# Gating of the last attended rows, statistics and turns of the third unit, and the first residual put in another order

**Profiler page.** One profiled execution on the slowest core, in us unless ns is written; L12 is line 12 of the kernel. 1 busy time (PEld: TensorE's weight loads), 2 busy tenths in 40 slices (PEclk: granted clock), 3 DMA queues, 4 the chain that ended last, 5 costly groups with the idle time before them and its releaser, 6 DMA issues.

```text
span 555.2 us, 14084 instructions
## 1 busy us (share of the span) xinstructions
PE 516.2 (93%) x5104; PEld 437.2 (79%) x5104; DVE 439.1 (79%) x1051; ACT 376.0 (68%) x596; POOL 290.0 (52%) x268
## 2 busy tenths in 40 slices
PE   3897999899999979998995999999999999999997
PEld 3665777778787867877774789999998989999996
DVE  5668798979898997888686587788788888888762
ACT  2448587858788786878475466767776666767750
POOL 3105243654746434453646556766676666766643
PEclk9989899999999999999798899999999999999999
DMA  8713095534435260452313312122221122122112
GB/s 218 194 41 89 2 295 145 154 87 128 108 103 133 55 183 3 112 128 77 87 47 98 86 39 85 65 72 86 85 85 58 65 85 85 56 78 86 39 40 76
DMA packets 52199, 52.14 MB, mean 94 GB/s; under 512 B 3609, under 2 KB 51377, under 8 KB 52153
## 3 DMA queue, kind: packets, MB, share of 16 engines
q1 hardware_dynamic: 50344, 50.58, 31.5%
q10 hardware_dynamic: 1808, 0.95, 0.7%
HBM read 34.72 MB, written 16.79 MB: 93 GB/s over the span
## 4 chain that ended last, share of the span: by engine, by line
PE 61%; DVE 17%; issue 7%; DMA 6%; ACT 3%; POOL 3%; SPq 2%; DVEq 0%; POOLq 0%; ACTq 0%
PE bank L950 18%; PE bank L978 18%; PE bank L686 3%; DVE row_max L1307 3%; PE bank L636 3%; DVE row_sum L1322 3%; PE bank L576 3%; PE bank L578 2%; PE bank L577 2%; DVE prob L1313 2%; PE bank L929 2%; PE bank L650 2%; DMA x_pair<-x_between 2%; DVE x_n L1358 1%; PE bank L699 1%
## 5 line engine op out<-in xcount | busy, mean ns | idle before, releaser
L978 PE MATMUL bank<-signs,act_hi 128*128 128x256 f32 x512 | 121.0, 278 | 1.5 <-DVE attn_tmp L1697 1.1
L1238 ACT ACTIVATE bank<-bank,ffn_small 128x512 f32<-128x512 f32 x128 | 95.3, 754 | 37.4 <-PE bank L950 37.4
L978 PE MATMUL bank<-signs,act_lo 128*128 128x256 f32 x512 | 120.6, 278 | 0.0
L1689 DVE TENSOR_TENSOR act_lo<-bank,act_hi 128x512 fp32r<-128x512 f32 x128 | 86.8, 689 | 32.4 <-ACT bank L1238 30.3
L978 PEld LDWEIGHTS bank<-signs,act_hi 128*128 128x128 f32 x512 | 96.4, 188 | 4.7 <-DVE act_lo L1689 2.1
L978 PEld LDWEIGHTS bank<-signs,act_lo 128*128 128x128 f32 x512 | 96.2, 188 | 2.5
L1236 ACT ACTIVATE act_hi<-bank,ffn_small 128x512 fp32r<-128x512 f32 x68 | 53.4, 785 | 43.4 <-PE bank L950 43.4
L1954 POOL TENSOR_TENSOR y<-y,y_tmp 128x256 f32<-128x256 f32 x64 | 47.4, 741 | 31.4 <-DVE y_tmp L1708 31.0
L1687 DVE CAST act_hi<-bank 128x512 fp32r<-128x512 f32 x60 | 41.0, 684 | 21.8 <-ACT bank L1238 21.8
L950 PE MATMUL bank<-h_hi,signs 128*128 128x512 f32 x128 | 52.6, 411 | 0.0
L950 PE MATMUL bank<-f_h_hi,signs 128*128 128x512 f32 x128 | 52.2, 408 | 0.0
(11 more groups left out here) (195 smaller groups left out, 1259.7 us busy)
## 6 DMA issues: line engine op xcount, KB each, us to landing
x_pair<-x_between SPq DMA_DIRECT2D x16, 512.0 KB, 3.9
out<-y SPq DMA_DIRECT2D x15, 512.0 KB, 3.0
x_pair<-in_x SPq DMA_DIRECT2D x24, 256.0 KB, 3.9
x_win<-in_x SPq DMA_DIRECT2D x16, 256.0 KB, 4.1
x_between<-x_win SPq DMA_DIRECT2D x16, 256.0 KB
x_rest<-in_x SPq DMA_DIRECT2D x8, 256.0 KB
x_between<-x_rest SPq DMA_DIRECT2D x8, 256.0 KB
f_gate_now<-gates_between SPq DMA_DIRECT2D x16, 128.0 KB, 3.7
```

What stands on the lines that cost most here:

```text
L978: done = nc.tensor.matmul(result[t % 2][:, 0:E], a[par][:, f, t * P:(t + 1) * P], w2_sign[:, f, :], start=f == 0 and a is act_hi, stop=f = ...
L1238: nc.scalar.activation(bank, bank, ACT.Gelu, scale=alpha1[:, f:f + 1], bias=bias1[:, f:f + 1]).then_inc(gelu_done, 1)
L1689: nc.vector.tensor_tensor(act_lo[par][:, f, :], bank, act_hi[par][:, f, :].bitcast(F32), ALU.subtract).then_inc(act_lo_ready, 1)
```

**Timings so far.**

| | before |
|---|---|
| median of 3 runs | 551.92 us |
| profiled execution, its own time | 557.19 us |
| its span | 555.2 us |
| TensorE / VectorE / ScalarE / GpSimd busy | 93% / 79% / 68% / 52% |
| chain that ended last, by engine | PE 61%, DVE 17%, issue 7%, DMA 6% |
| stretch 300 to 316 us: PE busy, granted clock | 10.63 of 16.00 us, 0.79 |
| stretch 316 to 332 us: PE busy, granted clock | 16.00 of 16.00 us, 1.00 |

**Reference program.**

```python
mod = (silu(c) @ wmod).reshape(8, 6, 1, 256); sa, ca, ga, sb, cb, gb = mod[:, 0..5]
ga, gb = sign(g) * max(|g|, 0.25) of each
h = layernorm(x) * (1 + ca) + sa                  # x: (8, 1024, 256) float32
x = x + ga * attention(h)                         # windows of 64 rows at stride 128, and one global token
h = layernorm(x) * (1 + cb) + sb
x = x + gb * (gelu(h @ bw1.T + b1) @ bw2.T + b2)  # bw = mean|w| * sign(w), 256 -> 1024 -> 256
```

**Change tried.** On VectorE the statistics of the third unit (number 2) move from unit 0, chunk 5, to unit 1, chunk 1, behind both gates of the attended rows; the gates come in unit 0, chunk 6, and unit 1, chunk 0, ahead of the low part. On TensorE the second attended product moves from the end of unit 0 behind the first up product of unit 1. The turns of the third unit, their modulation and low parts go from chunks 3 and 4 to 4 and 5 of unit 1. On GpSimd the residual of unit 0 moves from chunk 0 to chunk 5, behind the low parts of unit 1. The gate rows of the first two units are loaded ahead of the store of the window rows of the batch before the last.

```diff
--- before.py
+++ after.py
@@ -146,6 +146,12 @@
     if isinstance(v, int) and (v < 2 or v >= UNITS - 2):
         return (1, 3, 4 * (NB - 2) // 2, 2 * (NB - 1))[v if v < 2 else v - UNITS + 4]
     return v + 3 - 6 * par
+
+
+def turned_at(v):
+
+
+    return (4, 5) if isinstance(v, int) and v == 1 else (3, 4)
 
 
 def batch_at(v, par, it):
@@ -512,6 +518,9 @@
                     load_x_ln(b + 3, 0)
                 if isinstance(b, int) and b == 0:
                     load_ffn_weights()
+                if isinstance(b, int) and b == last:
+                    for v in range(2):
+                        load_unit_gate(v, batch_at(v, v, 0))
                 if known_from(b, 1):
                     store_win(b - 1, 1 - par)
 
@@ -560,8 +569,6 @@
 
             batches(sp, iteration)
             iteration(last, last_par)
-            for v in range(2):
-                load_unit_gate(v, batch_at(v, v, 0))
             over_units(sp, unit_iteration)
             sp.wait_ge(y_stored[0], 16 * UNITS // 2)
             sp.wait_ge(y_stored[1], 16 * (UNITS // 2 + 1))
@@ -994,8 +1001,6 @@
                     global_out()
                 if f == 6:
                     attended_out(0)
-                if f == 7:
-                    attended_out(1)
 
             def unit_iteration(v, par, it):
                 cur, prev, nxt = known_below(v, UNITS), known_from(v, 1), known_below(v, UNITS - 1)
@@ -1004,10 +1009,12 @@
                         up(v, par, f)
                     if isinstance(v, int) and v == 0:
                         attention_left(f)
+                    if isinstance(v, int) and v == 1 and f == 0:
+                        attended_out(1)
                     if f in DOWN_AT and prev:
                         down(v - 1, 1 - par, DOWN_AT.index(f))
-                    if f in (3, 4) and nxt:
-                        turn_unit(v + 1, f - 3)
+                    if f in turned_at(v) and nxt:
+                        turn_unit(v + 1, f - turned_at(v)[0])
 
             pe.wait_ge(silu_ready, 1)
             modulations(((SA, 0), (CA, 1)), mod_loaded, mod_full)
@@ -1246,8 +1253,8 @@
                         copy_turned(last, 3)
                     if isinstance(v, int) and v == 0 and f == 2:
                         take_last_inverse()
-                    if f in (3, 4) and known_below(v, UNITS - 1):
-                        modulate_unit(v + 1, 1 - par, f - 3)
+                    if f in turned_at(v) and known_below(v, UNITS - 1):
+                        modulate_unit(v + 1, 1 - par, f - turned_at(v)[0])
 
             act.dma_start(c_t[:], ct.rearrange("(c p) b -> p c b", p=P)).then_inc(c_loaded, 16)
             act.wait_ge(c_loaded, 16)
@@ -1715,28 +1722,30 @@
                     take_global_values()
                 if f == 4:
                     take_context(last, last_par, 1)
-                if f == 5:
-                    finish_tokens()
                 if f == 6:
                     gate_attended(0)
+                    finish_tokens()
 
             def unit_iteration(v, par, it):
-                if not isinstance(v, int) or 1 <= v < UNITS - 1:
+                if not isinstance(v, int) or 2 <= v < UNITS - 1:
                     f_steps["at"] = F_FIRST + F_STEPS * (v - 1)
                 cur, prev, nxt = known_below(v, UNITS), known_from(v, 1), known_below(v, UNITS - 1)
                 for f in range(FC):
+                    if isinstance(v, int) and v == 1 and f == 0:
+                        gate_attended(1)
                     if cur:
                         low_activation(v, par, f)
                     if isinstance(v, int) and v == 0:
                         attention_left(f)
-                    if isinstance(v, int) and v == 1 and f == 0:
-                        gate_attended(1)
+
+                    if isinstance(v, int) and v == 1 and f == 1:
+                        unit_statistics(2, 0)
                     if f in DOWN_AT and prev:
                         scale_result(v - 1, 1 - par, DOWN_AT.index(f))
-                    if f == 0 and nxt and prev:
+                    if f == (2 if isinstance(v, int) and v == 1 else 0) and nxt and prev:
                         pick_unit_modulation(v + 1, 1 - par, it + 1 if par else it)
                         normalise_unit(v + 1, 1 - par)
-                    if f == 5 and known_below(v, UNITS - 2):
+                    if f == 5 and known_from(v, 1) and known_below(v, UNITS - 2):
                         unit_statistics(v + 2, par)
 
             nc.vector.memset(neg_half[:], -0.5).then_inc(constants_ready, 1)
@@ -1931,6 +1940,9 @@
                     pool.wait_ge(stage_free[bank], nth)
                 if positive(TT * v - TT):
                     pool.wait_ge(scaled, TT * v - TT)
+                if positive(v):
+
+                    pool.wait_ge(y_started, v)
                 nc.gpsimd.tensor_tensor(out_scale[:, par, :], alpha2, f_gate_now[:, par, :],
                                         ALU.mult).then_inc(scale_ready, 1)
                 nc.gpsimd.tensor_tensor(out_bias[:], bias2, f_gate_now[:, par, :], ALU.mult).then_inc(
@@ -1957,18 +1969,20 @@
             def unit_iteration(v, par, it):
                 cur, prev, nxt = known_below(v, UNITS), known_from(v, 1), known_below(v, UNITS - 1)
                 for f in range(FC):
-                    if f == 6 and known_below(v, UNITS - 2):
+                    if f == 6 and prev and known_below(v, UNITS - 2):
                         unit_power(v + 2)
                     if f in DOWN_AT and prev:
                         add_result(v - 1, 1 - par, DOWN_AT.index(f))
-                    if f in (3, 4) and nxt:
-                        low_unit(v + 1, 1 - par, f - 3)
-                    if f == 0 and cur:
+                    if f in turned_at(v) and nxt:
+                        low_unit(v + 1, 1 - par, f - turned_at(v)[0])
+
+                    if f == (5 if isinstance(v, int) and v == 0 else 0) and cur:
                         start_y(v, par)
                     if isinstance(v, int) and v == 0 and f == 7:
                         add_attended(0)
-                    if isinstance(v, int) and v == 1 and f == 1:
+                    if isinstance(v, int) and v == 1 and f == 0:
                         add_attended(1)
+                        unit_power(2)
 
             nc.gpsimd.memset(v_diag[:], 0.0).then_inc(v_zeroed, 1)
             pool.wait_ge(constants_ready, 1)
```

**Outcome.** New time over old: 0.9882, so faster.

| | before | after |
|---|---|---|
| median | 551.97 us (4 runs) | 547.75 us (4 runs, 544.66 to 548.60) |
| ratio, 95% interval | 1 | 0.9882 [0.9838, 0.9926] |
| span of the profiled execution | 555.2 us | 546.8 us |
| stretch from the first attended product to unit 2 | 29.73 us | 21.98 us |

The ratio stands for 6.5 us (551.97 x 0.0118), its interval for 4.1 to 8.9 us; the two medians are 4.2 us apart.

What follows compares the result with a forecast made beforehand. TensorE was taken to set the end, busy without a gap from 312.5 us. About 9.3 us of waits and slow clock, less a new wait of some 2 us, gave about 7 us saved: 545.0 us, range 541.5 to 549.5.

Steps and rivals of the forecast that it cites:

- Why VectorE was late: At the first gate: VectorE stood in order at the third unit's statistics, whose input landed only at 300.9 us.
- The waits: On TensorE, 5.7 us before the second half of the last attended rows and 1.1 us before the first down product go.
- The clock: After TensorE's idle time: 1.9 us of slow clock in the attended product and some 0.6 us in four matmuls come back.
- The fill: Unit 2's up product fills TensorE's time until the gate at about 299.5; its low parts, ahead of the residual, end by 296.7.
- What is given back: Third unit's turn: later residual delays the row load, normalising ends near 311, TensorE arrives about 309; new wait some 2 us.
- The sum: Whole kernel: about 9.3 us gained, some 2 us given back, about 7 us saved; over 1% faster given 0.62.
- The feared other side: Late load stalls the turn and activations' low parts by 8 us or more, slow clock after: 552 to 554 us.

**Why the prediction was right.**

The main cause of the gain is that VectorE reaches the first gate of the attended rows 5.1 us earlier (298.34 us of the trace instead of 303.44), because the statistics of the third unit and the finishing of the global token's rows no longer stand ahead of it in its queue; TensorE had waited 5.7 us for that gate. With the statistics alone put back ahead of the gates, TensorE waited 8.42 us and the kernel was no longer faster (554.63 us, 1.0052 of the kernel before).

- **Why VectorE was late.** The prediction put it down to the statistics, "whose input landed only at 300.9 us". The place was right, the reason only in part: of the 6.1 us of VectorE's queue ahead of the gate it stood idle for the rows for 1.04 us only. The statistics themselves took 1.9 us, the finishing of the global token's rows 2.5 us and a low part 0.6 us. An earlier load could thus have brought the gate forward by about 1 us, the new order brought it forward by 5.1. The run with the statistics put back overstates their share, since the load goes out later in it and VectorE idles for 7.12 us. The token's part has no run of its own; an estimate from the trace of before: with the token's operations left ahead of the gate it would have come some 2 us later than it now does.
- **The waits.** Predicted: waits of 5.7 and 1.1 us go. They became 0 and 0.3 us; the second attended product started at 299.16 us of the trace instead of 304.27.
- **The clock.** Predicted: 1.9 us in the attended product and 0.6 in the next products come back, 2.5 in all. The product took 1.97 us instead of 3.75, the granted clock from 300 to 316 us was 1.00 instead of 0.79. With the order of before and idle TensorE time filled with useless products, about 2.4 us came back in the trace, with the gate as late as before. So the term has its size in the trace and is a term of its own; the run times of that kernel (ratio 0.997, interval 0.993 to 1.001) do not show it clear of zero.
- **The fill.** Predicted: the up product of the second unit bridges the time to the gate, because its low parts go ahead of the residual. It does bridge it (from 298.06 to the attended product at 299.16 us), but not for that reason: with the residual put back ahead of the low parts, the kernel took 547.71 us, as good as the change (547.75).
- **What is given back.** Predicted: the load of the third unit's rows goes out at about 300.6 us, lands near 304.5, normalising ends near 311, TensorE is at the turn at about 309, and that is "a new wait of some 2 us". The load went out at 300.27 and TensorE was at the turn at 309.1, but normalising ended at 309.9, so the wait was 0.9 us, half of the term. The load is not what the turn waits for: with the residual put back, the load went out 6.1 us earlier, counted from the first attended product, and the turn still waited 0.96 us, because VectorE has the gates, the token's rows and its low parts ahead of the statistics.
- **What was not seen.** The moved turns got no term of their own in the sum; they were only used to place the wait. With the turns put back one place TensorE waited 3.61 us instead of 0.9, the clock fell, and the time from the first attended product to the third unit grew by 5.3 us: without this part most of the gain is lost.
- **The sum.** Predicted 9.3 us less 2, so about 7. From the first attended product to the third unit the trace is 7.75 us shorter (29.73 to 21.98); the run times say 6.5 us by the ratio (4.1 to 8.9) and 4.2 by the medians, and 547.75 us lies within 541.5 to 549.5. Whether the kernel is more than 1% faster, which the prediction gave 0.62, the runs leave open. With the measured waits the sum is 9.3 - 0.9 - 0.3 = 8.1; the 0.35 us to 7.75 are not assigned. Terms and total are right; that the misread reasons cost nothing is luck in part, since the new order puts the gate ahead of all that stood in its way. The feared other side, a late load that stalls the turn for 8 us or more, did not come.

**What to carry to other kernels.**

When an engine waits for another one, list what stands ahead of the awaited instruction in that engine's queue, and split the time into idle and work: here a gate of 0.68 us stood behind 1.04 us of idle time and some 5 us of work that TensorE was not waiting for, and the engine that sets the end paid 5.7 us and then a slow clock. The 3.90 us transfer on the chain of waits could have brought the gate forward by 1.04 us at most, because VectorE had work of its own while it ran. Then find, part by part, what the move needs: put back alone, the statistics' place cost 8.4 us of the stretch and the turns' place 5.3, so neither part holds without the other, and the two do not add up to the gain of 7.75; the residual's place carried nothing. An earlier transfer gains nothing while the engine that uses it is late for another reason.

**What the runs showed of the hardware.**

A wait of 3.61 us on TensorE (the turns put back) cost 2.6 us more than itself; waits of up to 1.1 us were followed by no slow product. Longer waits did not cost more on top: about 2.4 us with the 5.71 us of the kernel before, and with the 8.42 us of the statistics put back about 1.6 us, the difference between a product of 3.55 and of 1.97 us. After the 3.61 us wait, products of 512 columns started 0.42 us apart and later 0.23 us apart, those of 256 columns 0.21 and then 0.12: the two levels of the clock, 1.2 and 2.4 GHz. The Trainium skill, "TensorE: Matmul & The Clock Gate", in the section "Wait — 56ns, not 53.3ns?", gives 426.7 ns and 215.7 ns from start to start for 512 columns at these levels; the trace agrees with the first and is a little above the second. How the loss depends on the length of a wait between 1.1 and 3.6 us no run here shows.
